# A state-space stage on VectorE: each product with C issued behind the next step's scan, with a ring of three scan results and three products

## The diff under test

The body of VectorE's loop is split into two functions, `scan(u)` and `weigh(u)`. Scan 0 is issued ahead of the loop; step u then issues scan u+1 and behind it product u. The scan results get three buffers instead of two and the products three instead of four; both live in one tile of the same total size. The waits move with the rings: scan u waits for product u-3 and the kept carry of step u-3 (before: u-2), and product u for TensorE's use of product u-3 (before: u-4). The wait for the stores of the routing tables stands ahead of scan 0 instead of products 0 to 3. Work on the other engines is the same.

```diff
+    NC = 3
+    NR = 3
...
-        work = sb("work", [P, NB + 4, HALF, T])
-        bx, hc = work[:, 0:NB], work[:, NB:NB + 4]
+        work = sb("work", [P, NB + NC + NR, HALF, T])
+        bx, hc, hh = work[:, 0:NB], work[:, NB:NB + NC], work[:, NB + NC:NB + NC + NR]
         rows = sb("rows", [P, 2, REC])
-        hh = sb("hh", [P, 2, HALF, T])
...
-            dve.wait_ge(s_zero, NA)
-            for u in range(STEPS):
+            def scan(u):
                 q, n = u // NU, u % NU
                 j = n // NST
+                if u == 0:
+                    dve.wait_ge(s_out, 32)
                 dve.wait_ge(s_bx, u + 1)
-                if u >= 2:
-                    dve.wait_ge(s_hc, u - 1)
-                if u >= 2 and ((u - 2) // NU) % 2 == 0:
-                    dve.wait_ge(s_carry, (u - 2) // NU // 2 * NU + (u - 2) % NU + 1)
+                if u >= NR:
+                    dve.wait_ge(s_hc, u - NR + 1)
+                    if (u - NR) // NU % 2 == 0:
+                        dve.wait_ge(s_carry, (u - NR) // NU // 2 * NU + (u - NR) % NU + 1)
                 dve.wait_ge(s_exp, (u + 1) * HALF)
                 if q % 2 == 1:
                     dve.wait_ge(s_fix, q // 2 * NU + n + 1)
-                dve.tensor_tensor_scan(hh[:, u % 2].rearrange("p i t -> p (i t)"), da[u % NA][:].rearrange("p i t -> p (i t)"),
+                dve.tensor_tensor_scan(hh[:, u % NR].rearrange("p i t -> p (i t)"), da[u % NA][:].rearrange("p i t -> p (i t)"),
                                        bx[:, u % NB].rearrange("p i t -> p (i t)"),
                                        0.0 if q % 2 == 0 else carry[:, n % NST, HALF * j:HALF * j + 1],
                                        ALU.mult, ALU.add).then_inc(s_scan, 1)
+
+            def weigh(u):
                 dve.wait_ge(s_cb, u + 1)
                 dve.wait_ge(s_scan, u + 1)
-                if u >= 4:
-                    dve.wait_ge(s_y, u - 3)
-                else:
-                    dve.wait_ge(s_out, 32)
-                dve.tensor_tensor(hc[:, u % 4], hh[:, u % 2],
+                if u >= NC:
+                    dve.wait_ge(s_y, u - NC + 1)
+                dve.tensor_tensor(hc[:, u % NC], hh[:, u % NR],
                                   cb[:].rearrange("p (o t) -> p o t", o=1).to_broadcast([P, HALF, T]), ALU.mult).then_inc(s_hc, 1)
+
+            dve.wait_ge(s_zero, NA)
+            scan(0)
+            for u in range(STEPS):
+                q, n = u // NU, u % NU
+                if u + 1 < STEPS:
+                    scan(u + 1)
+                weigh(u)
                 if n == 0 and q > 0:
                     finish(q - 1, 1)
                 if n == NST:
```

More of the change, by code:

```diff
@@ L1126, in mamba @@
         carry = sb("carry", [P, NST, KE])
-        plan = hc.rearrange("p a b t -> p (a b t)")
+        plan = work[:, NB:NB + NC + 1].rearrange("p a b t -> p (a b t)")
         used = [0]
@@ L1563, in keep @@
                     j = n // NST
-                    act.activation(carry[:, n % NST, HALF * j:HALF * (j + 1)], hh[:, u % 2, :, T - 1], ACT.Copy).then_inc(s_carry, 1)
+                    act.activation(carry[:, n % NST, HALF * j:HALF * (j + 1)], hh[:, u % NR, :, T - 1], ACT.Copy).then_inc(s_carry, 1)
             for q, n in slots[:8 + NU]:
@@ L1814, in _ @@
                     for i in range(HALF):
-                        last = mm(y[:, s, i * P:(i + 1) * P], hc[:, u % 4, i, s * P:(s + 1) * P], ident[:], is_transpose=True,
+                        last = mm(y[:, s, i * P:(i + 1) * P], hc[:, u % NC, i, s * P:(s + 1) * P], ident[:], is_transpose=True,
                                   start=False, stop=(n % NST == NST - 1 and s % 2 + i == 2), skip_group_check=True)
```

## The program it belongs to

```python
def _L1_attn_ref(resid, norm_w, skip_w, in_w, conv_w, conv_b, wd1, wd2, wd2_b, wB, wC, A_log, W_D, out_w):
    # width E_ = 512, N_ = 16 states, as given
    ...
    x = jax.nn.silu(xc)
    delta = jax.nn.softplus(jnp.einsum('blr,er->ble', jnp.einsum('ble,re->blr', x, wd1), wd2) + wd2_b)
    Bm = jnp.einsum('ble,ne->bln', x, wB)
    Cm = jnp.einsum('ble,ne->bln', x, wC)
    A = -jnp.exp(A_log)
    def step(h, inp):
        xt, dt, bt, ct = inp
        h = jnp.exp(dt[:, :, None] * A) * h + (dt * xt)[:, :, None] * bt[:, None, :]
        y = jnp.einsum('ben,bn->be', h, ct)
        return (h, y)
    ...
    y = jnp.swapaxes(ys, 0, 1) + W_D * x
    y = y * jax.nn.silu(skip)
    return resid + jnp.einsum('ble,de->bld', y, out_w)
```

## Baseline

| | |
|---|---|
| median of 3 runs | 2411.29 us (2408.7 to 2415.53) |
| span of the profiled execution | 2410.9 us |
| VectorE busy | 1900.5 us (79%) |
| TensorE busy | 2085.1 us (86%) |
| ScalarE busy | 1443.1 us (60%) |
| GpSimd busy | 1151.4 us (48%) |

### Profiler output for the unedited kernel

The page is one execution under the profiler, slowest core; times in us unless marked ns, Lnnn a source line. Parts: engine busy times, 40 slices in busy tenths (PEclk is TensorE's granted clock), DMA queues, the critical chain, the costliest instruction groups (busy, mean ns, idle before and its releaser), DMA issues. The chain is left out here.

```text
span 2410.9 us, 38533 instructions
## 1 busy us (share of the span) xinstructions
PE 2085.1 (86%) x12332; PEld 1689.9 (70%) x12332; DVE 1900.5 (79%) x2512; ACT 1443.1 (60%) x2564; POOL 1151.4 (48%) x751
## 2 busy tenths in 40 slices
PE   7999999998668787878888888665899999999995
PEld 5888878887324455555555555454899999999995
DVE  7566666565338999999999999996788888888883
ACT  7434555443256767667767676643677667666762
POOL 1110111010057989797979797972143434434342
PEclk9999999999778898989898989676999999999997
DMA  9010110110232232323232313140666666666763
GB/s 296 27 44 31 38 43 17 43 44 27 81 105 90 79 108 79 110 81 106 81 108 81 118 70 111 69 160 33 238 207 231 205 228 204 222 217 204 239 198 91
DMA packets 109264, 287.31 MB, mean 119 GB/s; under 512 B 20742, under 2 KB 85654, under 8 KB 90294
## 3 DMA queue, kind: packets, MB, share of 16 engines
q1 hardware_dynamic: 94870, 267.45, 31.4%
q0 software_dynamic: 14304, 18.75, 4.4%
HBM read 239.54 MB, written 50.82 MB: 120 GB/s over the span
## 5 line engine op out<-in xcount | busy, mean ns | idle before, releaser
L1386 POOL TENSOR_TENSOR m_work<-m_ux,m_bb 128x1024 f32<-128x1024 f32 x256 | 600.1, 2360 | 71.4 <-DVE m_hh L1695 64.8
L1543 ACT ACTIVATE m_da<-m_dl,m_A 128x512 f32<-128x512 f32 (+1 forms) x512 | 332.0, 681 | 194.4 <-DVE m_hh L1695 193.1
L2136 PE MATMUL e_h<-e_xTh,e_w1h 128*128 128x256 f32 x1248 | 353.8, 283 | 7.4 <-DVE e_xTl L2072 5.4
L2136 PE MATMUL e_h<-e_xTl,e_w1h 128*128 128x256 f32 x1248 | 349.8, 280 | 0.0
L2136 PE MATMUL e_h<-e_xTh,e_w1l 128*128 128x256 f32 x1248 | 349.7, 280 | 0.0
L1705 DVE TENSOR_TENSOR m_work<-m_hh,m_cb 128x1024 f32<-128x1024 f32 x256 | 312.6, 1221 | 38.2 <-PE m_cb L1786 17.4
L1815 PEld LDWEIGHTS m_y<-m_ident,m_work 128*128 128x128 f32 x2048 | 287.2, 161 | 56.5 <-issue 39.6
L1815 PE MATMUL m_y<-m_ident,m_work 128*128 128x128 f32 x2048 | 320.6, 308 | 1.2 <-DVE m_work L1705 1.2
L1695 DVE TENSOR_TENSOR_SCAN m_hh<-m_da,m_carry,m_work 128x1024 f32<-128x1024 f32 x128 | 299.9, 2343 | 6.1 <-ACT m_work L1554 6.1
L1695 DVE TENSOR_TENSOR_SCAN m_hh<-m_da,m_work 128x1024 f32<-128x1024 f32 x128 | 292.1, 2282 | 11.6 <-ACT m_carry L1564 6.2
L2032 ACT ACTIVATE e_sg<-e_h,e_b 128x256 f32<-128x256 f32 x312 | 145.9, 468 | 202.9 <-PE e_h L2136 202.9
(11 more groups left out here) (300 smaller groups left out, 4928.4 us busy)
## 6 DMA issues: line engine op xcount, KB each, us to landing
m_bb<-scratch_bT SPq DMA_DIRECT2D x64, 1024.0 KB, 4.8
m_first<-in_w SPq DMA_DIRECT2D x20, 2048.0 KB, 8.8
e_w<-in_w SPq DMA_DIRECT2D x19, 2048.0 KB, 8.5
m_first<-in_w SPq DMA_DIRECT2D x20, 1024.0 KB, 11.0
e_w<-in_w SPq DMA_DIRECT2D x19, 1024.0 KB, 11.2
scratch_rec<-empty SPq DMA_DIRECT2D x39, 260.0 KB, 8.4
e_xg<-scratch_rec SPq DMA_DIRECT2D x39, 260.0 KB, 2.8
e_b<-in_b SPq DMA_DIRECT2D x39, 128.0 KB, 3.1
```

The source lines that it names most:

```text
L1386: pool.tensor_tensor(bx[:, u % NB], ux[:, cols], slot.to_broadcast([P, HALF, T]), ALU.mult).then_inc(s_bx, 1)
L1543: act.activation(da[u % NA][:, i, i:T], dl[q % 2][:, e, i:T], ACT.Exp, scale=A[:, at:at + 1]).then_inc(s_exp, 1)
L2136: last = mm(hbank[m % HR][:, j], w[i][:, k, cols], x[i][:, k], start=(p == 0 and k == 0 and j == 0), stop=(p == 2 and k == KD - 1 and j == 1),
```

## On the chip

The kernel now needs 1.6% more time.

The changed kernel takes 2448.85 us against 2411.47 us, a ratio of 1.0164 (95% interval 1.0148 to 1.0181): slower by 37 us, outside the range and on the other side of the forecast. The profiled execution has a span of 2449.2 us, 38.3 us more than before.

A forecast was written before the change was run, and what follows sets the result against it. The prediction took VectorE to bound the kernel where the change acts: 43.5 us saved, less 9.5 for the loop through C and 4 for ScalarE waits, gives 30 us, so 2381 us, range 2370 to 2400.

The forecast's parts named there:

- The saving per step: On VectorE, a product no longer directly behind the scan it reads saves 0.17 us a step, at most 43.5 us.
- The rival that the 0.09 us belongs to any scan's end: On VectorE, the 0.09 us is not from the dependence; nothing saved, later waits some 8 us, 2419 us; no separate chance given.
- C's single buffer: The loop through TensorE stays as long, holding 56 steps at TensorE's pace; takes 9.5 us from the saving.
- The rings: The third scan buffer and the fewer products on VectorE neither add nor end a wait; no time either way.
- The waits for ScalarE: VectorE's 11.3 us of waits for ScalarE's carry and first-input repair come from ScalarE's bursts; meeting them earlier costs 4 us.

## Review

### Why the prediction was wrong

The prediction was a gain of 30 us, to 2381 us, and the kernel became 37 us slower (2448.85 against 2411.47 us).

**Main cause.** Each piece of the next chunk's projections and convolution stands on TensorE behind the product of a step. ScalarE copies the piece out of PSUM, in order, ahead of a later step's decay; and the scan needs that decay. Issuing the product one scan later moves every piece one scan later against the scans. Between the end of product u and scan u+4, which needs what stands behind the copy, there were three steps of 3.57 us (10.7 us) and are now two of 3.37 us (6.7 us). The chain over a convolution piece was done 8.09 us after product u before the change, in time; after it, scan u+4 could start only 7.86 us after product u, and VectorE stood idle for 0.51 us ahead of it. VectorE's waits for ScalarE rose from 12.3 to 84.7 us, and ScalarE's waits for pieces from 126.7 to 300.8 us, at the same work. With the new order kept and only the pieces put one step sooner on TensorE, the kernel took 2385.29 us, with 17.3 us of waits for ScalarE (the kernel before took 2409.28 us beside these runs). With the old order kept and only the pieces put one step later, it took 2459.39 us, with 55.9 us of them. The cause is thus shown from both sides. What the lower clock of TensorE adds in the chunks that lose most (0.84 to 0.86 of full speed against 0.88 to 0.90) is not separated from it.

**The saving per step: right.** The prediction took the start of the product 0.09 us after the scan that it reads for the price of that dependence, and expected 0.17 us a step. The most frequent step fell from 3.57 to 3.37 us, and from 3.51 to 3.32 in the chunks that start from zero: some 50 us in place of the 43.5 forecast. The rival that the 0.09 us belongs to any scan's end fell with that.

**C's single buffer: right in kind.** The prediction said that the loop product, spread of C, product keeps its length and holds back some steps, which takes 9.5 us from the saving. The waits for C went from 17.4 to 21.6 us, 4.2 us more; with the pieces put one step sooner they came to 30.2 us, 12.8 us more.

**The rings: right.** It said that the third scan buffer and the fewer products neither add nor end a wait. With the rings alone, in the old order, the kernel took 2408.73 us, a ratio of 0.9996 (0.9983 to 1.0009).

**The waits for ScalarE: the step that failed.** The prediction read 11.3 us of such waits as ScalarE's own bursts, and put their growth at 4 us; it measured 72.4 us. The one loop that the prediction followed over the engines leaves from a product and comes back at a product, through C. It did not follow the one that leaves from a product and comes back at a scan, over the piece and its copy. For that one the reordering is no exchange of neighbours but the loss of a step of slack. The 59.6 us of ScalarE's waits for the convolution pieces before the change, the largest of its kind, already showed that it stood close behind TensorE there; they cost VectorE little (12.3 us of waits for ScalarE in all), because the decay behind was needed only steps later. Growth was 84.7 - 12.3 = 72.4 us, and 4.2 us for C. Against some 50 us of steps saved that leaves about 27 us; the stage from the first to the last scan became 984.5 - 948.6 = 35.9 us longer. The remaining 9 us are not assigned in full: each wait also loses the overlap of about 0.1 us at its place, and there are some 40 waits more, which is an estimated 4 us. The span grew by 2.4 us more than the stage. The first scan started 3.2 us later (712.65 us against 709.41); the kernel with the rings alone has the same moved wait for the routing stores and started its first scan at 707.51 us, so the later start is not the price of that wait.

**How far the forecast held otherwise.** Once the pieces move with the order, the kernel takes 2385.29 us, 24 us under the kernel before, and its stage is 921.5 us long in place of 948.6. Of the some 50 us that the shorter steps save, 12.8 us go to the waits for C and 5.0 us to those for ScalarE. That this comes near the 30 us of the sum is in part luck: both the saving and the loss through C were larger than forecast, and the prediction was not made for this placing of the pieces.

**Sooner is not better by itself.** In the old order the same earlier place of the pieces gave 2535.41 us (ratio 1.0526), as TensorE then stood waiting for ScalarE's copy of the piece before and C came late, with 156.3 us of waits. I had expected 2398 to 2414 us. The place of a piece fits one order of VectorE's work; both have to be moved together.

### What to carry to other kernels

When a software pipeline is shifted on one engine, list every loop that leaves from an instruction on one side of the shift and comes back on the other, over all engines, and count its room in steps before and after; loops that stay on one side keep their length and are the easy ones. An idle time of a side engine that waits for another costs nothing as long as what stands behind it in its queue is not yet needed; look there first for lost slack. Shift what hangs on the moved instruction along with it, and check it against the order that it was placed for.

### What the runs showed of the hardware

A product on VectorE that reads the result of the scan directly ahead of it started 0.09 us after that scan's recorded end; with another scan between the two it started 0.10 us before the end of the one ahead. So a dependence on the neighbour costs nearly 0.2 us for 128 x 1024 f32 elements in these rows, a step of 3.57 against 3.36 us, and it came back at once when the order was put back (3.57 us).

The Trainium skill, page "VectorE: DVE Perf Modes", section "The DRAIN you can't avoid", reports that a semaphore after every one of eight copies took no longer than one after the last. No run here repeats that comparison, as every scan and product of both kernels signals a semaphore. What the change moved is the instruction that the product waits for, and in these traces a wait for the neighbour's result does have a price, the nearly 0.2 us above. The same section adds that a next instruction which is not held starts earlier, which agrees with the 0.10 us of overlap.
